# Splitting the edge attributes beside the projections, with the table stores on ScalarE's queue

**Profiler page.** One profiled execution on the slowest core, in us unless ns is written; L12 is line 12 of the kernel. 1 busy time (PEld: TensorE's weight loads), 2 busy tenths in 40 slices (PEclk: granted clock), 3 DMA queues, 4 the chain that ended last, 5 costly groups with the idle time before them and its releaser, 6 DMA issues. The chain is left out here.

```text
span 6606.4 us, 113715 instructions
## 1 busy us (share of the span) xinstructions
PE 4779.7 (72%) x23510; PEld 3520.9 (53%) x23510; DVE 3512.6 (53%) x8354; ACT 1745.5 (26%) x4826; POOL 2315.7 (35%) x1849
## 2 busy tenths in 40 slices
PE   3588799667777758718993498476786777777775
PEld 1233499644444623516882245366675666666664
DVE  4566533389999510142221302666666667666665
ACT  2233211145555100202220001233323333233331
POOL 1000000166665000030003000578827888188870
PEclk9999999879888879959996799789898889888887
DMA  2222333466665023018893131344424444244441
GB/s 97 99 85 87 94 119 117 131 162 155 154 155 146 20 108 126 18 34 252 263 262 109 77 136 46 103 120 118 118 78 115 117 119 119 74 118 119 118 110 58
DMA packets 693948, 768.66 MB, mean 116 GB/s; under 512 B 402774, under 2 KB 559154, under 8 KB 690607
## 3 DMA queue, kind: packets, MB, share of 16 engines
q1 hardware_dynamic: 413805, 469.70, 22.9%
q0 software_dynamic: 276800, 293.32, 17.9%
q10 hardware_dynamic: 3130, 3.20, 0.1%
HBM read 625.48 MB, written 138.39 MB: 116 GB/s over the span
## 5 line engine op out<-in xcount | busy, mean ns | idle before, releaser
L2021 POOL DMA_INDIRECT rel_got<-x_table,tile_src x1275 | 1601.4, 1256 | 1182.1 <-POOLq L2376 536.8
L2083 PE MATMUL banks<-rel_hot,rel_msg 125*128 125x150 f32 x5880 | 1209.2, 335 | 308.2 <-ACT rel_msg L2055 210.0
L2083 PEld LDWEIGHTS banks<-rel_hot,rel_msg 125*128 125x128 f32 x5880 | 970.0, 220 | 401.3 <-DVE acc L2111 301.3
L821 POOL DMA_INDIRECT kv_rows<-kv_table,kv_idx x450 | 545.9, 1213 | 1311.9 <-issue 1116.9
L2055 ACT ACTIVATE rel_msg<-rel_prod 125x256 f32<-125x256 f32 x1470 | 612.1, 417 | 1403.3 <-DVE rel_prod L2124 1376.9
L2111 DVE TENSOR_TENSOR acc<-acc,banks 128x300 f32 x1470 | 685.5, 466 | 248.5 <-PE banks L2083 232.5
L2124 DVE TENSOR_TENSOR rel_prod<-rel_got,banks 125x256 f32<-125x256 f32 x1470 | 610.1, 415 | 369.7 <-issue 183.0
L2068 PE MATMUL banks<-ew_parts,rel_attr 99*125 99x256 bf16 x1470 | 470.2, 320 | 327.1 <-DMA rel_attr<-attr_parts 323.6
L1347 PE MATMUL banks<-sum_adj,nodes 125*128 125x500 f32 (+1 forms) x1400 | 566.4, 565 | 192.6 <-DMA sum_adj<-adj 192.6
L1347 PEld LDWEIGHTS banks<-sum_adj,nodes 125*128 125x128 f32 x1400 | 255.8, 195 | 503.6 <-issue 293.8
L952 ACT ACTIVATE nodes<-kv_rows,nodes 125x64 f32<-125x64 f32 x1800 | 453.5, 334 | 155.1 <-PE banks L882 152.6
(11 more groups left out here) (383 smaller groups left out, 6911.7 us busy)
## 6 DMA issues: line engine op xcount, KB each, us to landing
w<-in_w SPq DMA_DIRECT2D x226, 512.0 KB
sum_adj<-adj SPq DMA_DIRECT2D x24, 3173.8 KB
rel_attr<-attr_parts SPq DMA_DIRECT2D x1470, 46.9 KB, 2.9
kv_table<-stage SPq DMA_DIRECT2D x25, 2000.0 KB
adj<-adj_stage SPq DMA_DIRECT2D x125, 317.4 KB
rel_got<-x_table,tile_src POOLq DMA_INDIRECT x1275, 4.1
attr_parts<-nodes SPq DMA_DIRECT2D x10, 1992.2 KB
xr<-row_table SPq DMA_DIRECT2D x113, 125.0 KB
```

The lines of the kernel that those rows point to most:

```text
L821: pool.indirect_dma_start(kv[:, s % KVRING, :], None, c.kv_table, bass.IndirectOffsetOnAxis(c.kv_idx[:, s:s + 1], 0))\
L2021: pool.indirect_dma_start(got[:, t % TRING, :], None, table, bass.IndirectOffsetOnAxis(c.tile_src[:, t:t + 1], 0))\
L2083: mm = pe.matmul(c.ps[6 + r % 2][:, k * COLS:(k + 1) * COLS], msg[:, r % BUFS, k * 128:(k + 1) * 128], hot[:, r, :], start=True, stop=True)
```

**Timings so far.**

- median of 3 runs: 6569.28 us (6568.0 to 6572.42)
- the profiled execution: 6608.18 us, span 6606.4 us
- PE, DVE, ACT, POOL busy in the span: 4779.7, 3512.6, 1745.5, 2315.7 us
- `slot_tables`: about 15 to 278 us
- `adjacency`: about 278 to 761 us
- `project`: about 767 to 1282 us
- PE busy, 850 to 1250 us: 400 of 400 us

**Task.**

```python
# layer 0
k = _typed_matmul(h, k_linears, node_type); v = _typed_matmul(h, v_linears, node_type)
...
q_att = jnp.einsum('nhd,rhde->rnhe', q, relation_att)
v_msg = jnp.einsum('nhd,rhde->rnhe', v, relation_msg)
...
# layer 3
ew = edge_attr @ edge_w + edge_b
...
msg = jax.nn.relu(x[src] * ew)
```

**Modification.** The split of the edge attributes leaves `slot_tables` and goes to `project`, where Pool does all of its seven passes and issues its loads and stores. It works on 40 pieces of 85 partitions x 500 elements with three buffers, which lie in the node buffers that `project` leaves free. The split of the edge weights goes to Pool too. The store of the key and value stage is issued by ScalarE, two turns after its tile's projection, ahead of the copies of the next tile; it was issued by SyncE three turns after.

```diff
--- before.py
+++ after.py
@@ slot_tables @@
-    AG, AH, AB = 5, 2, 2
-    T, K = EDGE_TILES // AG, ATTRS // AH
-    pieces = [(g, h) for g in range(AG) for h in range(AH)]
...
-        attr = sb("attr_in", [T, AB, K, P])
-        parts = c.both.bitcast(BF16).rearrange("p a t d -> p (a t d)")[0:T, 0:AB * PARTS * K * 2 * P]\
-            .rearrange("p (b q k h e) -> p b q k h e", b=AB, q=PARTS, k=K, h=2)
...
-                for n in range(AB):
-                    fetch(n)
-                for n, (g, h) in enumerate(pieces):
-                    sp.wait_ge(low, n + 1)
-                    if n + AB < len(pieces):
-                        fetch(n + AB)
-                    for copy in (high_copy, by_pool, mid_copy):
-                        sp.wait_ge(copy, n + 1)
-                    sp.dma_start(c.attr_parts[g * T:(g + 1) * T].rearrange("j (q k) b e -> j q (k b e)", q=PARTS)
-                                 [:, :, h * K * 2 * P:(h + 1) * K * 2 * P],
-                                 parts[:, n % AB].rearrange("j q k b e -> j q (k b e)")).then_inc(attr_out[n % AB], 16)
...
-            @block.scalar
-            def _(act):
-                for n in range(len(pieces) + 1):
-                    if n >= 1:
-                        b = (n - 1) % AB
-                        act.wait_ge(rest, n)
-                        act.copy(parts[:, b, 0, :, 1, :], attr[:, b]).then_inc(mid, 1)
-                        act.wait_ge(mid, n)
-                        act.copy(parts[:, b, 1, :, 1, :], parts[:, b, 0, :, 1, :]).then_inc(mid_copy, 1)
-                    if n < len(pieces):
-                        b = n % AB
-                        act.wait_ge(attr_in[b], 16 * (n // AB + 1))
-                        if n >= AB:
-                            act.wait_ge(attr_out[b], 16 * (n // AB))
-                        act.copy(parts[:, b, 0, :, 0, :], attr[:, b]).then_inc(high, 1)
-                        act.wait_ge(high, n + 1)
-                        act.copy(parts[:, b, 1, :, 0, :], parts[:, b, 0, :, 0, :]).then_inc(high_copy, 1)
...
-                for n in range(len(pieces)):
-                    pool.wait_ge(high, n + 1)
-                    pool.tensor_copy(parts[:, n % AB, 2, :, 0, :], parts[:, n % AB, 0, :, 0, :]).then_inc(by_pool, 1)
...
-                def split_next():
-
-                    n = next(pieces_left, None)
-                    if n is None:
-                        return
-                    if n == 0:
-                        put = Chain(v, ew_chain)
-                        v.wait_ge(ew_load, 32)
-                        put(v.tensor_copy(ew_split[:, 0, :], ew[:, :]))
-                        put(v.tensor_tensor(ew[:, :], ew[:, :], ew_split[:, 0, :], ALU.subtract))
-                        put(v.tensor_copy(ew_split[:, 1, :], ew[:, :]))
-                        put(v.tensor_tensor(ew_split[:, 2, :], ew[:, :], ew_split[:, 1, :], ALU.subtract))
-                        v.sem_inc(ew_done, 1)
-                    if n >= 1:
-                        b = (n - 1) % AB
-                        v.wait_ge(mid, n)
-                        v.tensor_tensor(parts[:, b, 2, :, 1, :], attr[:, b], parts[:, b, 0, :, 1, :], ALU.subtract)\
-                            .then_inc(low, 1)
-                    if n < len(pieces):
-                        v.wait_ge(high, n + 1)
-                        v.tensor_tensor(attr[:, n % AB], attr[:, n % AB], parts[:, n % AB, 0, :, 0, :], ALU.subtract)\
-                            .then_inc(rest, 1)
...
                     v.sem_inc(ask, 1)
-                    split_next()
                     v.wait_ge(mm_done, 2 * turn + 1)
...
@@ project @@
+        AG, AH, AB = 5, 8, 3
+        T, K = EDGE_TILES // AG, ATTRS // AH
+        pieces = [(g, h) for g in range(AG) for h in range(AH)]
+        attr = flat(c.nodes)[0:T, 0:AB * K * P].rearrange("p (b k e) -> p b k e", b=AB, k=K)
+        in16 = 2 * AB * K * P
+        parts = c.both.bitcast(BF16).rearrange("p a t d -> p (a t d)")[0:T, in16:in16 + AB * PARTS * K * 2 * P]\
+            .rearrange("p (b q k h e) -> p b q k h e", b=AB, q=PARTS, k=K, h=2)
...
+            @block.gpsimd
+            def _(pool):
+                def fetch(n):
+                    g, h = pieces[n]
+                    pool.dma_start(attr[:, n % AB], c.attrT[g * T:(g + 1) * T, h * K:(h + 1) * K, :])\
+                        .then_inc(attr_in[n % AB], 16)
+
+                def store(n):
+                    g, h = pieces[n]
+                    pool.wait_ge(splits, 4 * (n + 1))
+                    pool.dma_start(c.attr_parts[g * T:(g + 1) * T].rearrange("j (q k) b e -> j q (k b e)", q=PARTS)
+                                   [:, :, h * K * 2 * P:(h + 1) * K * 2 * P],
+                                   parts[:, n % AB].rearrange("j q k b e -> j q (k b e)")).then_inc(attr_out[n % AB], 16)
+                pool.dma_start(ew[0:ATTRS, :], c.edge_w).then_inc(ew_load, 16)
+                pool.dma_start(ew[ATTRS:ATTRS + 1, :], c.edge_b).then_inc(ew_load, 16)
+                for n in range(AB):
+                    fetch(n)
+                put = Chain(pool, ew_chain)
+                pool.wait_ge(ew_load, 32)
+                put(pool.tensor_copy(ew_split[:, 0, :], ew[:, :]))
+                put(pool.tensor_tensor(ew[:, :], ew[:, :], ew_split[:, 0, :], ALU.subtract))
+                put(pool.tensor_copy(ew_split[:, 1, :], ew[:, :]))
+                put(pool.tensor_tensor(ew_split[:, 2, :], ew[:, :], ew_split[:, 1, :], ALU.subtract))
+                for row, b, part in ((0, 0, 0), (1, 0, 1), (2, 0, 2), (0, 1, 0), (1, 1, 1), (2, 1, 0)):
+                    pool.dma_start(c.ew_parts[row * ATTRS:(row + 1) * ATTRS, b, :], ew_split[0:ATTRS, part, :])\
+                        .then_inc(ew_put, 16)
+                for q in range(PARTS):
+                    row = PARTS * ATTRS + q
+                    pool.dma_start(c.ew_parts[row:row + 1, 0, :], ew_split[ATTRS:ATTRS + 1, q, :]).then_inc(ew_put, 16)
+                for n in range(len(pieces)):
+                    b = n % AB
+                    pool.wait_ge(attr_in[b], 16 * (n // AB + 1))
+                    if n >= AB:
+                        pool.wait_ge(attr_out[b], 16 * (n // AB))
+                    pool.tensor_copy(parts[:, b, 0, :, 0, :], attr[:, b]).then_inc(high, 1)
+                    pool.wait_ge(high, n + 1)
+                    pool.tensor_tensor(attr[:, b], attr[:, b], parts[:, b, 0, :, 0, :], ALU.subtract).then_inc(rest, 1)
+                    pool.tensor_copy(parts[:, b, 1, :, 0, :], parts[:, b, 0, :, 0, :]).then_inc(splits, 1)
+                    pool.wait_ge(rest, n + 1)
+                    pool.tensor_copy(parts[:, b, 0, :, 1, :], attr[:, b]).then_inc(mid, 1)
+                    pool.tensor_copy(parts[:, b, 2, :, 0, :], parts[:, b, 0, :, 0, :]).then_inc(splits, 1)
+                    pool.wait_ge(mid, n + 1)
+                    pool.tensor_tensor(parts[:, b, 2, :, 1, :], attr[:, b], parts[:, b, 0, :, 1, :], ALU.subtract)\
+                        .then_inc(splits, 1)
+                    pool.tensor_copy(parts[:, b, 1, :, 1, :], parts[:, b, 0, :, 1, :]).then_inc(splits, 1)
+                    store(n)
+                    if n + AB < len(pieces):
+                        fetch(n + AB)
+                pool.wait_ge(ew_put, 16 * (2 * PARTS + PARTS))
...
-                def store(t, b, uses):
-                    sp.wait_ge(rel_act, 4 * t + 4)
-                    sp.wait_ge(rel_dve, 4 * t + 4)
-                    to = c.kv_table.rearrange("(r n) d -> n r d", r=RELS)
-                    to = to[t * P:(t + 1) * P] if isinstance(t, int) else to[ds(t * P, P)]
-                    sp.dma_start(to, stage[:, b]).then_inc(stored[b], 16)
-                in_steps(sp, (0, fetch), (3, store))
-                sp.wait_ge(stored[0], 16 * 13)
-                sp.wait_ge(stored[1], 16 * 12)
+                in_steps(sp, (0, fetch))
...
-                in_steps(a, (0, projected), (1, take))
+
+                def store(t, b, uses):
+                    a.wait_ge(rel_act, 4 * t + 4)
+                    a.wait_ge(rel_dve, 4 * t + 4)
+                    to = c.kv_table.rearrange("(r n) d -> n r d", r=RELS)
+                    to = to[t * P:(t + 1) * P] if isinstance(t, int) else to[ds(t * P, P)]
+                    a.dma_start(to, stage[:, b]).then_inc(stored[b], 16)
+                in_steps(a, (0, projected), (2, store), (1, take))
+                a.wait_ge(stored[0], 16 * 13)
+                a.wait_ge(stored[1], 16 * 12)
```

More of the change, by code:

```diff
@@ L298, in _ @@
[L298 to L304, removed]
@@ L305, in _ @@
-                sp.wait_ge(ew_put, 16 * (2 * PARTS + PARTS))
-                for b in range(AB):
-                    sp.wait_ge(attr_out[b], 16 * len(pieces[b::AB]))
-            @block.scalar
-            def _(act):
-                for n in range(len(pieces) + 1):
-                    if n >= 1:
-                        b = (n - 1) % AB
-                        act.wait_ge(rest, n)
```

(44 more changed lines are left out.)

**Forecast.** VectorE's program order was taken to set the end of slot_tables, and TensorE, without a gap, to bound project. From 6569 us, minus 111 saved, plus 32 (25 DMA, 7 start), came 6490 us, between 6455 and 6540.

**Effect.** Run time stayed within half a per cent, down by 0.28%.

The changed kernel takes 6552.23 us (median of 11 runs, 6538.24 to 6570.29) against 6572.33 us for the kernel before, measured on the same chip (11 runs, 6560.67 to 6581.92): a ratio of 0.9972, 95% interval 0.9960 to 0.9983. It is 20 us faster where 80 were forecast.

What follows compares the result with a forecast made beforehand.

Steps and rivals of the forecast that it cites:

- What slot_tables gives: In slot_tables: second turn 87.8 us to about 34, third 56.7 to about 10, some 10 before the first picks; 111 saved.
- Whether Pool has the time: In project: Pool's split takes 9 to 11 us a piece, 360 to 440 us for 40, inside the 515 us stage.
- I count 1 us a tile, 25 us: In project: DMA cost of the split's added traffic and the store's later issue, 1 us a tile, 25 us.
- for Pool and VectorE delaying each other at the start: In project, at the start: Pool and VectorE delay each other, costing 7 us.
- strongest rival: In project: split's transfers share the store's engines, 26 us a tile, about 180 lost, 6640 us; slower by over 0.2%: 0.07.
- the later issue against the reuse of the buffer: In project: the store is issued some 10 us later against its buffer's reuse; counted within the 25 us.

**Why the direction was right and the size wrong.**

The kernel became 20 us faster, and 80 were forecast. The main cause: while Pool's transfers of the edge attributes ran, the five DMA engines that carry the key and value stores were full, and a store of 2000 KB was worked off every 29.4 us in place of 18.6, nine times over. The stage `project` grew from 520.5 to 633.3 us and took back 113 of the 120 us that `slot_tables` had lost. That the kernel came out faster at all owes something to luck: gain and cost were all but equal. With the store spread over more engines by cutting it in 120 and 5 partitions, and nothing else changed, the kernel took 6441.0 us, 111 less; with the split's traffic left out, 6467.2 us.

*What slot_tables gives.* The prediction took this stage, which loses the split, turn by turn: nothing from the matmuls that pick edges in the first, 54 and 47 us from the second and third, 10 from what precedes them, 111 in all. Measured were 120.3: 58.4 and 50.1 us from the two turns, the remaining 12 nearly all ahead of the second. The step held, because each turn was rebuilt from what would be left in it, TensorE's picks included. VectorE's busy time and waits in the same stretch added up to about 157 us, but in the first turn they had run beside 45 us of picks.

*Whether Pool has the time.* For the 40 pieces of the split 9 to 11 us each and 360 to 440 us in all were estimated. It issued its stores from 670.5 to 977.5 us, 40 pieces at 7.9 us. It fitted, but that it was faster was no help: the same bytes came in 310 us, at 88 GB/s instead of 68.

*What the stores lose.* Here the prediction failed: "I count 1 us a tile, 25 us". That term has no working; beside it stands only that a 2048 kB store takes 16 us of a period of 18.6, from the 128 GB/s that the last store reached alone. Measured were 97 us, in nine tiles of 29.4 us instead of 18.6, from 739.35 to 1004.29 us; with 7 us at the start and 9 at the end of the stage they make the 113 by which it grew. The two busiest queues over these nine tiles (packets, MB, share of 16 engines; q0 is Pool's, q10 the store's):

```profile
q0 software_dynamic: 10518, 21.34, 28.2%
q10 hardware_dynamic: 9371, 19.09, 21.5%
```

The term had too little for the cost and for the time in which it falls. Pool's transfers held 28.2% of 16 engines, which is 75 us of every engine if evenly spread. The store's packets took longer beside them: a store needed 19.6 us of its five engines, from the second line, where it needs 17.1 once Pool is done; nine times the difference is 22 us. And against these stood some 10 us of slack: of the 18.6 us of a tile 17.1 are the store's own and 0.4 those of x's transfers (2.1% of 16 engines), and nine tiles had to take nearly all the traffic, not 24. That gives 87 of the 97 us; TensorE, with nothing to spare in this stage, paid for it.

*What comes at the ends.* The 7 us "for Pool and VectorE delaying each other at the start" were measured as 7: the first matmul comes 31.0 us into the stage and not 23.8, and VectorE's 24 passes ahead of it took 772 ns each in place of 603. Some 9 us at the last tile weren't seen: the later issue puts two stores 8 us apart there, and it costs as much without the split.

*The way to the other side.* The prediction's strongest rival put all of the split's traffic on the third of the engines that carries the store, 180 us lost and 6640 us. The place was the right one and the loss about half of it, as Pool's transfers used these engines without being confined to them. What the prediction lacked was a case between the rival and its own sum.

*Where the store is issued.* The prediction named the later issue against the reuse of the buffer as a part of its 25 us. With the store moved alone, the kernel before took 6586.8 us, a ratio of 1.0012 with 1 inside its interval. With the split on Pool and the store put back on SyncE's queue it took 6575.2 us, some 15 to 23 us more than the changed kernel, as the tiles of x then landed behind the stores, 46 us after their issue and not 10.

What stays open: the trace doesn't name engines. That the table store ran on five is borne out by its share of 0.33, by its five small packets, which became 20 with the cut in 120 and 5 partitions, and by what that cut did to the time. A store of Pool's alone held a share of 0.31, five engines too; that its transfers fall evenly on all 16 in the course of the stage is inferred from the sums (5.0 of 5 engines full) and wasn't tried by itself. Of the 20 us between the medians the stages up to the end of project account for 8.

**What to carry to other kernels.**

Before traffic goes beside a stage that stores, ask on how many engines the store runs: a steady DMA share of 0.31 can be five engines that are nearly full, with eleven all but idle. Slack has to be counted on those engines, over the tiles during which the new traffic really flows, and the new traffic priced in engine time, not in bytes. When a partition count such as 125 keeps a transfer on few engines, cutting off the part that divides well (120 + 5) may be what makes such a move pay: here it gave 111 us beside the split's traffic, where the move by itself gave 20. In the kernel before, TensorE had no gap in the steady state that the cut could have closed, and it wasn't tried there.

**What the hardware showed that was not expected.**

Spread over more engines, the store took more engine time for the same bytes: a share of 0.51 at 119 GB/s, against 0.31 at 117 in the changed kernel once Pool was done. The last one went from issue at 1159.9 us to its end at 1173.2, 13 us, while three times the engines would have made some 5 of the 16 that it took alone on five. What limits it there wasn't tried.

TensorE's granted clock fell to 0.85 on average from 750 to 950 us, between its levels of 1.2 and 2.4 GHz, as TensorE waited 5 to 11 us in every tile; in the two kernels without these waits it was 1.00 in the same window. By this trace it set nothing: in each of these tiles TensorE came to wait again, for a copy that waited for a store.
